# Cross attention in float32: value products of a sample in one item, a result in one VectorE operation

## The diff under test

The values of a sample are one item of 32 products in one step (1, then 4s+1, and 27 for the last sample), which fill both shared banks, and one ScalarE copy of 1024 columns takes them out. Results of samples 0 to 5 and 7 are one VectorE operation that reads the accumulator, adds the bias and the input; those of samples 0 to 5 stand behind the row maxima of every fourth step. Sample 6 keeps its two operations on ScalarE and GpSimd.

```diff
-VALUE_ITEMS = [(s, j) for s in range(B) for j in range(2)]
-VALUE_STEPS = ([1, 2] + [4 * s + 1 + 2 * j for s in range(1, B - 2) for j in range(2)]
-               + [4 * B - 7, 4 * B - 6, 4 * B - 5, 4 * B - 4])
+VALUE_STEPS = [1] + [4 * s + 1 for s in range(1, B - 1)] + [4 * B - 5]
...
-            def project_values(n):
-                s, j = VALUE_ITEMS[n]
+            def project_values(s):
...
-                for i in range(KB // 4):
+                for i in range(KB // 2):
                     for hp in range(HP):
                         for b in range(2):
                             r = C * b
-                            kb = KB // 2 * j + 2 * i + b
+                            kb = 2 * i + b
                             mm = pe.matmul(shared_banks[QB * hp:QB * hp + QB, b, P * i:P * i + P],
                                            ctx_sb[r:r + C, s, QB * kb:QB * kb + QB], u[r:r + C, hp, :, :],
                                            start=True, stop=True)
...
-                wait_value_copied(pe, 2 * s + (1 if parts[-1] > 0 else 0))
+                wait_value_copied(pe, s)
                 if parts[0] == 0 and steps.start == 0 and s >= 2:
-                    pe.wait_ge(y_biased_ready, s - 1)
+                    pe.wait_ge(y_ready, s - 1)
...
-            def copy_values(n):
-                s, j = VALUE_ITEMS[n]
-                act.wait_ge(v_summed, n + 1)
-                act.copy(v[:, s, KB // 2 * j:KB // 2 * (j + 1), :, :].rearrange("r (i b) o c -> r b i (o c)", b=2),
-                         shared_banks[:, :, 0:2 * P].rearrange("r b (i x) -> r b i x", i=2)).then_inc(v_copied, 1)
+            def copy_values(s):
+                act.wait_ge(v_summed, s + 1)
+                act.copy(v[:, s, :, :, :].rearrange("r (i b) o c -> r b i (o c)", b=2),
+                         shared_banks[:, :, :].rearrange("r b (i x) -> r b i x", i=KB // 2)).then_inc(v_copied, 1)
...
-                if i >= 2 * BLOCKS and i % BLOCKS == 0:
-                    add_output_bias(i // BLOCKS - 2)
             for o in range(2):
                 divide_last(o)
             add_output_bias(B - 2)
...
-            def last_result():
-                s = B - 1
+            def result(s):
                 dve.wait_ge(mixed, s + 1)
-                dve.scalar_tensor_tensor(out=y[:, s, :], in0=acc[s % 2][:, 0:QH], scalar=out_bias[:, 0:1],
-                                         in1=x_res_sb[:, s, :], op0=ALU.add, op1=ALU.add).then_inc(last_y_ready, 1)
+                ins = dve.scalar_tensor_tensor(out=y[:, s, :], in0=acc[s % 2][:, 0:QH], scalar=out_bias[:, 0:1],
+                                               in1=x_res_sb[:, s, :], op0=ALU.add, op1=ALU.add)
...
                 if i == 2:
                     output_bias()
+                if i >= 2 * BLOCKS and i % BLOCKS == 0:
+                    result(i // BLOCKS - 2)
...
-                if k > 2 * BLOCKS and k % BLOCKS == 2:
-                    result(k // BLOCKS - 2)
             for o in range(2):
                 divide_half(STEPS - 2, o)
-            result(B - 3)
             result(B - 2)
```

More of the change, by code:

```diff
@@ L78, in value_items @@
 def value_items(i):
-    return [n for n, step in enumerate(VALUE_STEPS) if step == i]
+    return [s for s, step in enumerate(VALUE_STEPS) if step == i]
 SHARED_ORDER = [("query", 2)]
@@ L146, in build @@
         v = sb("v", [P, B, KB, 2, C])
-        y_biased = sb("y_biased", [P, 2, QH])
+        y_biased = sb("y_biased", [P, QH])
         y = sb("y", [P, B, QH])
@@ L195, in build @@
         y_biased_ready, y_ready, last_y_ready = sem("y_biased_ready"), sem("y_ready"), sem("last_y_ready")
+        second_last_y_ready = sem("second_last_y_ready")
         first, rest = slice(0, PAIR), slice(PAIR, B)
@@ L207, in wait_first_queries_copied, with wait_value_copied @@
             eng.wait_ge(t_odd_copied, part + 1)
-        def wait_value_copied(eng, n):
-            eng.wait_ge(v_copied, n + 1)
+        def wait_value_copied(eng, s):
+            eng.wait_ge(v_copied, s + 1)
         def wait_shared_free(eng, item):
@@ L229, in store @@
             def store(s):
-                if s < B - 1:
+                if s < B - 2:
                     sync.wait_ge(y_ready, s + 1)
+                elif s == B - 2:
+                    sync.wait_ge(second_last_y_ready, 1)
                 else:
@@ L350, in project_queries @@
                 mm.then_inc(t_summed, 1)
-            def project_values(n):
-                s, j = VALUE_ITEMS[n]
+            def project_values(s):
                 pe.wait_ge(u_ready, 1)
-                wait_shared_free(pe, ("value", n))
+                wait_shared_free(pe, ("value", s))
                 if s == 0:
@@ L515, in divide_last @@
                 ins.then_inc(last_probs_ready, 1)
-            def copy_values(n):
-                s, j = VALUE_ITEMS[n]
-                act.wait_ge(v_summed, n + 1)
-                act.copy(v[:, s, KB // 2 * j:KB // 2 * (j + 1), :, :].rearrange("r (i b) o c -> r b i (o c)", b=2),
-                         shared_banks[:, :, 0:2 * P].rearrange("r b (i x) -> r b i x", i=2)).then_inc(v_copied, 1)
+            def copy_values(s):
+                act.wait_ge(v_summed, s + 1)
+                act.copy(v[:, s, :, :, :].rearrange("r (i b) o c -> r b i (o c)", b=2),
+                         shared_banks[:, :, :].rearrange("r b (i x) -> r b i x", i=KB // 2)).then_inc(v_copied, 1)
             def add_output_bias(s):
[L524 to L527, removed]
+                act.wait_ge(out_bias_ready, 1)
                 act.wait_ge(mixed, s + 1)
-                act.activation(y_biased[:, s % 2, :], acc[s % 2][:, 0:QH], ACT.Identity, bias=out_bias[:, 0:1]
+                act.activation(y_biased[:, :], acc[s % 2][:, 0:QH], ACT.Identity, bias=out_bias[:, 0:1]
                                ).then_inc(y_biased_ready, 1)
@@ L676, in turn_quarter @@
                               ).then_inc(last_turned, 1)
-            def last_result():
-                s = B - 1
+            def result(s):
                 dve.wait_ge(mixed, s + 1)
-                dve.scalar_tensor_tensor(out=y[:, s, :], in0=acc[s % 2][:, 0:QH], scalar=out_bias[:, 0:1],
-                                         in1=x_res_sb[:, s, :], op0=ALU.add, op1=ALU.add).then_inc(last_y_ready, 1)
+                ins = dve.scalar_tensor_tensor(out=y[:, s, :], in0=acc[s % 2][:, 0:QH], scalar=out_bias[:, 0:1],
+                                               in1=x_res_sb[:, s, :], op0=ALU.add, op1=ALU.add)
+                if s < B - 1:
+                    ins.then_inc(y_ready, 1)
+                else:
+                    ins.then_inc(last_y_ready, 1)
             dve.wait_ge(x_res_first_loaded, 16)
@@ L722, in _ @@
                 turn_quarter(STEPS - 1, 1, quarter)
-            last_result()
+            result(B - 1)
         @block.gpsimd
@@ L758, in result @@
             def result(s):
-                pool.wait_ge(y_biased_ready, s + 1)
-                pool.tensor_tensor(y[:, s, :], y_biased[:, s % 2, :], x_res_sb[:, s, :], ALU.add).then_inc(y_ready, 1)
+                pool.wait_ge(y_biased_ready, 1)
+                pool.tensor_tensor(y[:, s, :], y_biased[:, :], x_res_sb[:, s, :], ALU.add).then_inc(second_last_y_ready, 1)
             def divide(k):
```

## What the kernel has to compute

```python
# x: (64, 64, 256) samples, channels, positions; context: (64, 64, 256); 8 heads of 64 channels
xn = (x - mean(x, (1, 2))) * rsqrt(var(x, (1, 2)) + 1e-5) * gamma + beta
q  = einsum('oc,ncs->nos', Wq, xn) + bq
k, v = split(einsum('od,nds->nos', Wkv, context) + bkv)
att = softmax(einsum('nhqc,nhkc->nhqk', q * c**-0.25, k * c**-0.25), axis=-1)
y   = einsum('nhqk,nhkc->nhqc', att, v)
y   = y.transpose(0, 1, 3, 2).reshape(n, h * c, s)
out = x + einsum('co,nos->ncs', Wo, y) + bo
```

## Baseline

| What | Value |
|---|---|
| Time, median of 3 runs | 105.92 us (105.88 to 105.97) |
| The profiled execution: its own time | 105.69 us |
| The profiled execution: span of its slowest core | 103.9 us |
| Spans of the 8 cores | 103.2 to 103.9 us, granted TensorE clock 0.998 to 1.000 |
| TensorE matmul busy | 97.2 us, 94% |
| VectorE busy | 86.5 us, 83% |
| ScalarE busy | 86.0 us, 83% |
| GpSimd busy | 71.8 us, 69% |
| Chain that ended last: TensorE's share | 78% |
| Row maxima, L638 | 32 operations, mean 1222 ns |
| Transposes of whole steps, L656 | 30 operations, mean 1219 ns |
| VectorE idle before L638, ended by scores | 4.0 us |
| Exponentials, L467, and their reads of the sum | 128 each, mean 490 and 222 ns |
| Copies of values, L520 | 16, mean 609 ns |
| Bias additions of results, L529, from 30 to 94 us | 6, mean 369 ns |

### One profiled run, no edit

The page is one execution under the profiler, slowest core; times in us unless marked ns, Lnnn a source line. Parts: engine busy times, 40 slices in busy tenths (PEclk is TensorE's granted clock), DMA queues, the critical chain, the costliest instruction groups (busy, mean ns, idle before and its releaser), DMA issues.

```text
span 103.9 us, 3850 instructions; the slowest of 8 cores (103.2 to 103.9 us)
## 1 busy us (share of the span) xinstructions
PE 97.2 (94%) x1572; PEld 75.3 (72%) x1572; DVE 86.5 (83%) x139; ACT 86.0 (83%) x318; POOL 71.8 (69%) x54
## 2 busy tenths in 40 slices
PE   6999967998689999999999999999999999999990
PEld 6998745785477777777777777777777777778980
DVE  0226789895999999999999999999999999999951
ACT  0403599886599999999999999999999999997930
POOL 1015008579977799789978997899787678666810
PEclk9999999999999999999999999999999999999999
DMA  2989910000000000001000000010001000000010
GB/s 70 181 232 355 332 50 0 0 6 3 3 0 6 0 0 6 0 1 30 0 6 3 25 0 6 0 35 0 0 0 32 0 6 3 25 6 0 6 50 25
DMA packets 2753, 3.91 MB, mean 38 GB/s; under 512 B 432, under 2 KB 2224, under 8 KB 2736
## 3 DMA queue, kind: packets, MB, share of 16 engines
q1 hardware_dynamic: 2160, 3.15, 10.1%
q10 hardware_dynamic: 576, 0.53, 2.4%
HBM read 3.15 MB, written 0.52 MB: 35 GB/s over the span
## 4 chain that ended last, share of the span: by engine, by line
PE 78%; DVE 6%; POOL 6%; ACT 5%; issue 3%; POOLq 0%
PE score_banks L384 28%; PE acc_banks L401 27%; PE shared_banks L366 8%; PE shared_banks L254 7%; PE shared_banks L348 6%; ACT probs L467 4%; DVE neg_max L638 2%; POOL probs L771 2%; POOL probs L765 2%; POOL rstd L732 1%; DVE turned L666 1%; ACT t L498 1%; DVE xhat L605 1%; PE acc_banks L327 1%; PE shared_banks L293 1%
## 5 line engine op out<-in xcount | busy, mean ns | idle before, releaser
L765 POOL TENSOR_TENSOR probs<-probs,recip 128x1024 f32<-128x1024 f32 x30 | 56.7, 1893 | 17.2 <-DVE recip L644 17.2
L467 ACT ACTIVATE probs<-score_banks,neg_max 128x256 f32<-128x256 f32 x128 | 59.3, 490 | 0.7 <-DVE neg_max L638 0.6
L638 DVE TENSOR_REDUCE neg_max<-score_banks 128x4 f32<-128x1024 f32 x32 | 39.1, 1222 | 4.8 <-PE score_banks L384 4.0
L384 PE MATMUL score_banks<-ctx_sb,t 64*128 64x256 f32 x256 | 36.2, 401 | 1.5 <-ACT probs L467 1.4
L656 DVE STREAM_TRANSPOSE turned<-probs 128x1024 f32<-128x1024 f32 x30 | 36.6, 1219 | 1.1 <-POOL probs L765 1.1
L401 PE MATMUL acc_banks<-turned,v 128*64 128x128 f32 (+1 forms) x576 | 34.1, 266 | 0.2 <-DVE turned L666 0.2
L401 PEld LDWEIGHTS acc_banks<-turned,v 128*64 128x64 f32 x576 | 27.8, 137 | 7.1 <-issue 6.1
L467 ACT ACTIVATION_READ_ACCUMULATOR probs<-score_banks,neg_max 128x1 f32 x128 | 28.4, 222 | 0.0
L384 PEld LDWEIGHTS score_banks<-ctx_sb,t 64*128 64x128 f32 x256 | 22.4, 186 | 8.2 <-issue 5.0
L498 ACT ACTIVATE t<-shared_banks,d_col 128x256 f32<-128x256 f32 x26 | 11.1, 484 | 1.1 <-PE shared_banks L348 1.1
L520 ACT COPY v<-shared_banks 128x512 f32<-128x512 f32 x16 | 9.7, 609 | 2.2 <-PE shared_banks L366 2.0
(11 more groups left out here) (57 smaller groups left out, 39.1 us busy)
## 6 DMA issues: line engine op xcount, KB each, us to landing
ctx_sb<-ctx_rest SPq DMA_DIRECT2D x1, 896.0 KB, 9.2
x_sb<-x_rest SPq DMA_DIRECT2D x1, 768.0 KB, 7.3
out<-y SPq DMA_DIRECT2D x8, 64.0 KB, 1.6
x_res_sb<-x_res_rest SPq DMA_DIRECT2D x1, 384.0 KB, 4.5
wvo_sb<-wvo ACTq DMA_DIRECT2D x1, 256.0 KB, 5.5
wk_sb<-wk ACTq DMA_DIRECT2D x1, 128.0 KB, 3.0
x_res_sb<-x_res_first SPq DMA_DIRECT2D x1, 128.0 KB, 2.8
wq_sb<-wq ACTq DMA_DIRECT2D x1, 128.0 KB, 3.2
```

The source lines that it names most:

```text
L384: mm = pe.matmul(score_banks[k % SCORE_SLOTS][:, o, K * half:K * half + K], t[r:r + C, s, BLOCKS * half + j, :, :], ctx_sb[r:r + C, s, :], ...
L467: ins = act.activation(probs[:, k % PROB_SLOTS, o, half, :], score_banks[k % SCORE_SLOTS][:, o, K * half:K * half + K], ACT.Exp, bias=neg_ ...
L638: dve.tensor_reduce(neg_max[:, k, :], score_banks[k % SCORE_SLOTS][:, :, :].rearrange("r o (t k) -> r (o t) k", t=2), AX.X, ALU.max, negat ...
L765: pool.tensor_tensor(rows, rows, recip[:, k, :].unsqueeze(2).broadcast_to([P, 4, K]), ALU.mult).then_inc(probs_ready, 1)
```

## Forecast, written ahead of the run

TensorE was taken to bound the middle, with VectorE close behind. The terms, -0.85 us in the middle, +0.2 at the start and +0.35 near the end, summed to -0.3 us, giving 105.6 us, range 104.9 to 106.6.

## On the chip

The edit cost 2.1% of the run time.

The changed kernel took 108.22 us, median of six runs (107.38 to 108.66), against 105.92 before. The ratio is 1.0213, with a 95% interval of 1.0165 to 1.0262. It is slower by 2.3 us; the prediction was 105.6, range 104.9 to 106.6.

The account below looks back on a forecast made before the run.

Parts of the forecast that it names:

- TensorE bounds the middle, and one item of 64 recorded products saves 0.20 us over two of 32: Middle: TensorE's chain sets the time; one value item takes about 1.00 us instead of 1.20, a sample 10.2 instead of 10.38.
- Some 0.12 us a sample are left, 0.85 us in all: Middle, seven samples: VectorE's 10.25 us and the longer copy leave some 0.12 of 0.20 us a sample, about 0.85 in all.
- The start gives back 0.2 us, because the variance is later: Step 1: the variance sum behind the values comes 0.4 us later; about 0.2 us of this reaches the chain.
- The end gives back 0.35 us: Near the end: last values ahead of step 30's scores and a result ahead of the last row maxima cost about 0.35 us.
- What ScalarE and GpSimd are relieved of is not on the path: Work taken off ScalarE and GpSimd: claimed not to be on the path, with no term in the sum.
- The other side was named as 106.6 us, with nothing gained in the middle: Rival: 64 products take 1.20 us, start and end cost 0.7 us, giving 106.6; chance of slower by over 0.2%: 0.33.

## Review

### Why the prediction was wrong

The main cause of the loss is TensorE's clock. With all values of sample 0 in step 1, the sum for the variance, which stands behind them, comes later, and so does the normalised third sample, for which TensorE waits in step 3. Its gap there grew from 1.43 to 1.84 us, and after it the granted clock fell to half on four of eight cores in the profiled execution; a core that fell lost up to 1.07 us against one that did not, and the time is that of the slowest core. Filling the gap with two more fillers, which are matmuls that compute nothing, brought 108.22 us to 106.63. Taking two fillers out of the kernel before, with nothing else changed, made the gap 1.87 us, produced the same half clock and cost 1.00 us.

Point by point:

- *TensorE bounds the middle, and one item of 64 recorded products saves 0.20 us over two of 32.* The first holds: its chain runs almost without a break before and after. The term was mis-sized: the saving measured 0.11 us (1.09 against 1.20). I had taken the 0.20 us between 0.40 of weight loads and 0.60 on the chain as paid once per group. In the longer item that difference is again 0.20 (0.89 of loads, 1.09 on the chain), but its loads took 0.09 us more than twice 0.40.
- *Some 0.12 us a sample are left, 0.85 us in all.* This step failed. A sample took 10.40 us, after 10.41, and the whole middle, from the query products after the gap to the scores of step 25, 55.60 after 55.68. Most of the miss is the smaller saving, 0.11 for 0.20; the waits that came back, 0.10, are near the 0.08 that I had allowed. Of these, 0.06 lie at the scores two steps after the values, behind the longer copy, where I had looked. The other 0.04 lie where I had not: after a step with 64 products VectorE gets the next scores late (0.38 us idle), and the first mix of the next sample waits for its transpose. VectorE's sum did not set this: it was busy for 9.88 us of such a sample, not the 10.25 I had counted.
- *The start gives back 0.2 us, because the variance is later.* This is the step with the largest error. The place was right, the size low: from the sum of the means to the query products after the gap, 8.26 us became 8.61, so 0.35 us. With sample 0 alone back in two items, the kernel took 106.17 us, 0.46 less than with the gap merely filled. What I did not ask is what a longer wait of TensorE there does to its clock. The kernel before spends fillers on just this stretch, and I counted the delay as if TensorE came back from it at the speed of before. The clock stood in the sum at nothing, without a reason, and cost 1.59 us.
- *The end gives back 0.35 us.* The size was about right: 0.40 us up to the last row maxima, less 0.12 behind them. But the result is not what costs there: put into the kernel before by itself, it left this stretch at 11.87 us, after 11.86. So the 0.40 come with the place of the last values, alone or together with the result. The result by itself cost about 0.2 us (106.08 against 105.85) outside the span, where the prediction had no term.
- *What ScalarE and GpSimd are relieved of is not on the path.* This holds: ScalarE's busy time fell from 86.0 to 83.3 us and GpSimd's from 71.8 to 69.5, and no time came of it.
- *The other side was named as 106.6 us, with nothing gained in the middle.* That is nearly what the kernel takes when the gap is filled (106.63), but in part by luck: its reason, 64 products in 1.20 us, was not so (1.09), and what lies outside the span was not in it.

By the times, the account is 1.59 us for the clock, 0.46 for the late start and 0.32 for the rest, 2.37 us against the 105.85 us that the kernel before took beside these runs. The 1.59 is a median between two kinds of runs: three of the changed kernel took 107.38 to 107.83 us, 0.75 to 1.2 us above the median of the filled one, and three, with a core at a mean clock of 0.968, 108.62 to 108.66, 2.0 us above. By the traces, the part without the clock is 0.35 us at the start, 0.19 from the query products to the end of the chain (75.04 after 74.85) and about 0.24 outside the span, 0.78 in all, as measured (106.63 against 105.85).

### What to carry to other kernels

Where TensorE waits for a chain on other engines, read the length of the gap and the granted clock behind it on every core before moving any work in front of that chain: 0.41 us more gap cost 1.6 us here, and two fillers that compute nothing bought it back. Before counting on a shorter group of the bounding engine, ask which engine is fed by that group and how far it falls behind in a longer step; an engine with 4 us of idle time in all can still be late at one place in each sample. Undoing the change for one sample of eight told a cost of the start from a cost of every sample with one kernel. And the time less the span of the slowest core is a row of its own: with the results alone in one VectorE operation the chain behind the gap did not grow, but this row went from about 1.8 to about 2.05 us.

### What the runs showed of the hardware that was not expected

A gap of 1.83 to 1.85 us in the changed kernel let the clock of one core fall and that of another not, in the same execution and behind the same instructions: cores 2, 3, 6 and 7 fell, the other four did not, and other runs had other cores. With gaps of 1.39 to 1.43 us, in the kernel before, with the gap filled, with the result alone and with sample 0 in two items, no core of the profiled executions fell. With the gap at 1.87 or 1.88 us in the kernel before, four of eight did. What decides which core falls is not shown, nor whether the length of the gap alone matters or also the work just ahead of it, since each of these edits changed both. Three of the six runs of the changed kernel had cores with a mean clock of 0.968 and spans of 106.5 or 106.6 us, about as much again below the others; no trace of those runs was taken, so where they lost it is open.
